# One edge tile in fifteen takes its source features from columns kept in SBUF, not from a gather

**Profile.** The page is one execution under the profiler, slowest core; times in us unless marked ns, Lnnn a source line. Parts: engine busy times, 40 slices in busy tenths (PEclk is TensorE's granted clock), DMA queues, the critical chain, the costliest instruction groups (busy, mean ns, idle before and its releaser), DMA issues.

```text
span 12854.3 us, 138414 instructions
## 1 busy us (share of the span) xinstructions
PE 7050.3 (55%) x26735; PEld 5559.8 (43%) x26735; DVE 5492.7 (43%) x13723; ACT 1285.2 (10%) x4110; POOL 9654.6 (75%) x9989
## 2 busy tenths in 40 slices
PE   5444444444444533333333333347777777777777
PEld 4444444444444533333333333335555555555555
DVE  6555555555555333333333333343333333333332
ACT  1000000000000000000000000011111111111111
POOL 5777777777777677777777777767777777777777
PEclk5555555555555555555555555555555555555555
DMA  3333333333333333333333333343333333333333
GB/s 112 88 88 88 89 88 88 88 89 88 88 88 89 105 92 92 92 92 92 92 92 92 92 92 92 92 106 87 87 86 86 87 86 87 86 86 86 87 86 93
DMA packets 980878, 1162.54 MB, mean 90 GB/s; under 512 B 504975, under 2 KB 752753, under 8 KB 980603
## 3 DMA queue, kind: packets, MB, share of 16 engines
q0 software_dynamic: 319200, 490.93, 19.9%
q1 hardware_dynamic: 661546, 671.36, 15.5%
q10 hardware_dynamic: 112, 0.04, 0.0%
HBM read 651.86 MB, written 509.46 MB: 90 GB/s over the span
## 4 chain that ended last, share of the span: by engine, by line
POOL 44%; issue 33%; DMA 12%; DVE 11%; POOLq 1%; PE 0%; DVEq 0%; ACT 0%; ACTq 0%; SPq 0%
POOL rows_ring L453 42%; DMA rows_ring<-table,src_ring 11%; DVE state_ring L979 7%; DVE rows_ring L964 3%; POOL agg L488 2%; POOLq L263 1%; DVE act_t L858 0%; PE bank L543 0%; DVEq L963 0%; PE bank L518 0%; DMA agg<-running,row_ring 0%; DMA resid<-in_x 0%; POOLq L451 0%; DMA fix_vals<-running,fix_row 0%; DMA running<-fix_vals,fix_row 0%
## 5 line engine op out<-in xcount | busy, mean ns | idle before, releaser
L453 POOL DMA_INDIRECT rows_ring<-table,src_ring x9675 | 9337.0, 965 | 3046.2 <-issue 2792.6
L598 PE MATMUL bank<-w_edge_sb,attr_ring 32*128 32x96 f32 x12900 | 3150.6, 427 | 2460.6 <-DMA attr_ring<-in_ea 2459.5
L964 DVE TENSOR_TENSOR rows_ring<-bank,rows_ring 128x480 f32<-128x480 f32 x1935 | 1272.4, 658 | 6556.3 <-DMA rows_ring<-table,src_ring 6533.8
L598 PEld LDWEIGHTS bank<-w_edge_sb,attr_ring 32*128 32x128 f32 x12900 | 2842.9, 324 | 2703.4 <-issue 2612.7
L979 DVE SCALAR_TENSOR_TENSOR state_ring<-state_ring,keep_ring,rows_ring 128x96 f32<-128x96 f32 x9675 | 3113.6, 322 | 445.3 <-DVE rows_ring L964 126.5
L616 PE MATMUL bank<-attr_ring,w_h_sb 18*96 18x512 f32 x1290 | 1297.7, 1107 | 929.6 <-DMA attr_ring<-in_ea 927.4
L606 PE MATMUL bank<-lo_hot,hi_hot 128*98 128x128 bf16 x3225 | 496.6, 319 | 2181.7 <-DVE hi_hot L958 2181.7
L629 PE MATMUL bank<-w_e_sb,hid_ring 97*128 97x96 f32 x6450 | 1579.4, 432 | 0.0
L629 PEld LDWEIGHTS bank<-w_e_sb,hid_ring 97*128 97x128 f32 x6450 | 1423.8, 329 | 178.7 <-issue 178.7
L606 PEld LDWEIGHTS bank<-lo_hot,hi_hot 128*98 128x98 bf16 x3225 | 360.5, 194 | 2337.3 <-DVE hi_hot L958 2337.1
L761 ACT ACTIVATE keep_ring<-keep_mul,far_below 128x5 f32 (+1 forms) x1290 | 385.7, 299 | 7788.5 <-DVE state_ring L979 7788.0
(11 more groups left out here) (101 smaller groups left out, 1077.5 us busy)
## 6 DMA issues: line engine op xcount, KB each, us to landing
running<-state_ring SPq DMA_DIRECT2D x1935, 240.0 KB, 2.0
rows_ring<-table,src_ring POOLq DMA_INDIRECT x9675, 2.6
attr_ring<-in_ea SPq DMA_DIRECT2D x1290, 80.0 KB, 2.2
src_ring<-in_src SPq DMA_DIRECT2D x1935, 2.5 KB, 1.7
attr_ring<-in_ea SPq DMA_DIRECT2D x645, 45.0 KB
feat_dram<-feat_t SPq DMA_DIRECT2D x42, 336.0 KB, 3.7
prev_t<-feat_dram SPq DMA_DIRECT2D x42, 336.0 KB, 3.5
table<-store SPq DMA_DIRECT2D x28, 336.0 KB, 2.4
```

Source lines behind the costliest of these rows:

```text
L453: pool.indirect_dma_start(rows_ring[:, r, c, :], None, table[k][:, :], bass.IndirectOffsetOnAxis(ap=src_ring[:, r, c:c + 1], axis=0),).the ...
L598: last = nc.tensor.matmul(term[r][:, c * D:c * D + D], attr_ring[0:DE0, r, c * P:c * P + P], w[:, :], start=True, stop=True)
L964: v.tensor_tensor(flat(rows_ring[:, r]), term[r][:, 0:BD], flat(rows_ring[:, r]), join).then_inc(combined[k], 1)
```

**Starting point.**

| item | value |
|---|---|
| median of three runs | 12,868.99 us |
| profiled execution: its span | 12,854.3 us |
| GpSimd (POOL) busy | 9,654.6 us, 75% |
| TensorE (PE) matmul busy | 7,050.3 us, 55% |
| VectorE (DVE) busy | 5,492.7 us, 43% |
| ScalarE (ACT) busy | 1,285.2 us, 10% |
| chain of work that ended last | POOL 44%, issue 33%, DMA 12%, DVE 11% |
| the chain by line | gather L453 42%, its transfer 11%, scan L979 7% |
| granted TensorE clock | 0.50 in the edge layers |

**Computes.**

```
# layers 0 and 1 (edge_attr has 32 columns)
msg = x[src] @ W_msg + edge_attr @ W_edge
agg = segment_max(msg, dst);  agg = where(isneginf(agg), 0, agg)
out = leaky_relu(agg + x @ W_root + b)
# layer 2 (edge_attr has 17 columns), x = relu(layernorm(...)) ahead of it
w   = relu(edge_attr @ W1.T + b1) @ W2.T + b2
agg = segment_sum(w * x[src], dst)
out = relu(x @ Ws.T + bs + agg @ Wn.T + bn)
```

**Change tried.** The transposed features of all nodes stay in SBUF (`feat_all`), written by the transposes of a node phase and read by the matmuls of the next. In each step, the last tile of the third batch isn't gathered. SyncE loads its 128 node numbers into one partition in four groups of 32; ScalarE (three groups) and VectorE (one group) load the numbers into registers and copy one column of `feat_all` for each into `col_rows`. In layers 0 and 1 TensorE multiplies that block by the message weights into the tile's edge term, and the scan reads it from PSUM; in layer 2 it transposes the block and VectorE copies it out.

```diff
+GROUP = 32
+ACT_GROUPS = RING
+DVE_GROUPS = P // GROUP - ACT_GROUPS
+COL_R, COL_C = RING - 1, SB - 1
+POOL_TILES = [SB - (r == COL_R) for r in range(RING)]
...
+        idx_rows = sb("idx_rows", [1, P // GROUP, GROUP], I32)
+        col_rows = sb("col_rows", [D, P])
...
-        feat_t = sb("feat_t", [D, NRING, NB * P])
-        prev_t = sb("prev_t", [D + 2, NRING, NB * P])
+        feat_all = sb("feat_all", [D + 2, NPAD])
...
+        feat_cols = feat_all[:, :].rearrange("d (p t) -> d t p", t=NT)
+
+        def node_tile(rows, i, q, c, n=1):
+
+            return feat_cols[0:rows, bass.ds((i * NRING + q) * NB + c, n), :]
+
+        def copy_columns(eng, op, kind, g):
+
+            _, cols = nc.values_load_multi_w_load_instructions(
+                idx_rows[0:1, g, :], engines=[kind], min_val=0, max_val=N - 1,
+                skip_runtime_bounds_check_because="src holds node numbers")
+            for j, col in enumerate(cols):
+                last = op(col_rows[:, g * GROUP + j:g * GROUP + j + 1], feat_all[0:D, bass.ds(col, 1)])
+            return last
...
# SyncE: a group's node numbers; in the step, and the transposed features no longer go by HBM
-                    sp.dma_start(prev_t[0:D, q, :], feat_dram[k - 1][:, node_batch_t(i, q)]
-                                 ).then_inc(prev_loaded[k][q], 16)
...
-                        sp.dma_start(feat_dram[k][:, node_batch_t(i, q)], feat_t[:, q, :]
-                                     ).then_inc(feat_stored[k][q], 16)
...
+                rows = src[g * GROUP:(g + 1) * GROUP, bass.ds((i * RING + COL_R) * SB + COL_C, 1)]
+                with nc.allow_non_contiguous_dma("one index of each lane"):
+                    sp.dma_start(idx_rows[0:1, g, :], rows.rearrange("p o -> o p")).then_inc(idx_loaded[g], 16)
...
+                            sp.wait_ge(act_copied[k], i * ACT_GROUPS + r + 1)
+                            sp.sem_inc(idx_turn, 1)
+                            load_idx(k, i + 1, r)
...
# GpSimd
-                        for c in range(SB):
+                        for c in range(POOL_TILES[r]):
...
# TensorE, layers 0 and 1
+                        if r == COL_R:
+
+                            pe.wait_ge(act_copied[k], (i + 1) * ACT_GROUPS)
+                            pe.wait_ge(dve_copied[k], (i + 1) * DVE_GROUPS)
+                            last = nc.tensor.matmul(term[r][:, COL_C * D:COL_C * D + D], col_rows[:, :],
+                                                    MSG_W[k][:, :], start=False, stop=True)
...
# TensorE, layer 2
+                    if r == COL_R:
+
+                        pe.wait_ge(act_copied[k], (i + 1) * ACT_GROUPS)
+                        pe.wait_ge(dve_copied[k], (i + 1) * DVE_GROUPS)
+                        nc.tensor.transpose(turned_ps[:, 0:D], col_rows[:, :], ident[0:D, 0:D])
...
# ScalarE, in every batch r of a step
+                        act.wait_ge(idx_loaded[r], (k * ITERS + i + 1) * 16)
+                        if not first:
+
+                            act.wait_ge(term_ready[k], (i - 1) * RING + COL_R + 1)
+                        act.sem_inc(act_turn, 1)
+                        copy_columns(act, nc.scalar.copy, mybir.EngineType.Activation, r
+                                     ).then_inc(act_copied[k], 1)
...
# VectorE, after the scan of the first batch of a step
+                            dve.wait_ge(idx_loaded[ACT_GROUPS], (k * ITERS + i + 1) * 16)
+                            if not first:
+
+                                dve.wait_ge(term_ready[k], (i - 1) * RING + COL_R + 1)
+                            dve.sem_inc(dve_turn, 1)
+                            copy_columns(dve, v.tensor_copy, mybir.EngineType.DVE, ACT_GROUPS
+                                         ).then_inc(dve_copied[k], 1)
```

More of the change, by code:

```diff
@@ L84, in gnn_program @@
         running = dram("running", [P * T + 1, D])
-        feat_dram = [dram(f"feat_dram{k}", [D, NPAD]) for k in range(3)]
         node_row_dram = dram("node_row_dram", [HI, P], I32)
@@ L167, in gnn_program @@
         tail_ps, shift_ps, whole_ps, before_ps = bank[3], bank[4], bank[5], bank[6]
+        turned_ps = bank[5]
         tr_ps = bank[0:2]
@@ L202, in gnn_program @@
         LAYERS = range(3)
-        src_loaded = [[sem(f"src_loaded_{k}_{r}") for r in range(RING)] for k in LAYERS]
-        attr_loaded = [[sem(f"attr_loaded_{k}_{r}") for r in range(RING)] for k in LAYERS]
+        src_loaded = [sem(f"src_loaded_{r}") for r in range(RING)]
+        attr_loaded = [sem(f"attr_loaded_{r}") for r in range(RING)]
         gathered = [[sem(f"gathered_{k}_{r}") for r in range(RING)] for k in LAYERS]
-        dumped = [[sem(f"dumped_{k}_{r}") for r in range(RING)] for k in LAYERS]
+        dumped = [sem(f"dumped_{r}") for r in range(RING)]
         gather_turn = sem("gather_turn")
@@ L212, in gnn_program @@
         scanned = [sem(f"batch_scanned_{k}") for k in LAYERS]
+        idx_loaded = [sem(f"column_indices_loaded_{g}") for g in range(P // GROUP)]
+        cols_kept = sem("turned_columns_kept")
+        act_turn, dve_turn, idx_turn = sem("scalar_turn"), sem("vector_turn"), sem("index_turn")
+        act_copied = [sem(f"columns_copied_by_scalar_{k}") for k in LAYERS]
+        dve_copied = [sem(f"columns_copied_by_vector_{k}") for k in LAYERS]
         state_init = [sem(f"state_init_{k}") for k in LAYERS]
@@ L243, in gnn_program @@
         root_kept = sem("root_terms_kept")
-        feat_stored = {k: [sem(f"features_stored_{k}_{q}") for q in range(NRING)] for k in (0, 1, 2)}
-        prev_loaded = {k: [sem(f"features_loaded_{k}_{q}") for q in range(NRING)] for k in (1, 2, 3)}
+        s_feat_ones = sem("feature_ones_rows_ready")
         store_ready = [sem(f"store_rows_ready_{k}") for k in PHASES]
@@ L269, in node_loop, with skewed_steps @@
                 body(i, False)
+        def skewed_steps(iters, ring, lead, follow, start=None):
+            steps = iters * ring
+            lead(0, 0, True)
+            for b in range(steps):
+                i, r = divmod(b, ring)
+                if start:
+                    start(i, r, i == 0)
+                if b + 1 < steps:
+                    lead((b + 1) // ring, (b + 1) % ring, b + 1 < ring)
+                follow(i, r, i == 0)
         def skewed_loop(eng, iters, ring, lead, follow, ahead=1, start=None):
@@ L292, in skewed_loop @@
                 body(i, False, iters - i)
-        def node_batch_t(i, q):
-            return bass.ds((i * NRING + q) * (NB * P), NB * P)
+        feat_cols = feat_all[:, :].rearrange("d (p t) -> d t p", t=NT)
[8 more added lines that the diff above has]
+            return last
         def node_cols(i, q):
@@ L314, in loads @@
                                  ).then_inc(rowidx_loaded[k][q], 16)
-                    if not first:
-                        sp.wait_ge(root_done[k], (i - 1) * NRING + q + 1)
-                    sp.dma_start(prev_t[0:D, q, :], feat_dram[k - 1][:, node_batch_t(i, q)]
-                                 ).then_inc(prev_loaded[k][q], 16)
                 def stores(i, q, first):
@@ L323, in stores @@
                         first_loads(k)
-                    if k < 3:
-                        sp.wait_ge(feat_t_ready[k], i * NRING + q + 1)
-                        sp.dma_start(feat_dram[k][:, node_batch_t(i, q)], feat_t[:, q, :]
-                                     ).then_inc(feat_stored[k][q], 16)
                     sp.wait_ge(feat_ready[2] if k == 2 else store_ready[k], i * NRING + q + 1)
@@ L356, in node_phase @@
                     sp.wait_ge(s_noderow_w, 16)
[L357 to L361, removed]
                 skewed_loop(sp, NITERS, NRING, loads, stores, ahead=NRING + 1)
             def load_src(k, b, r):
-                sp.dma_start(src_ring[:, r, :], src[:, bass.ds(b * SB, SB)]).then_inc(src_loaded[k][r], 16)
+                sp.dma_start(src_ring[:, r, :], src[:, bass.ds(b * SB, SB)]).then_inc(src_loaded[r], 16)
             def load_attr(k, b, r):
@@ L369, in load_attr, with load_idx @@
                 sp.dma_start(attr_ring[0:width, r, :], attr[:, bass.ds(b * (SB * P), SB * P)]
-                             ).then_inc(attr_loaded[k][r], 16)
+                             ).then_inc(attr_loaded[r], 16)
+            def load_idx(k, i, g):
+                rows = src[g * GROUP:(g + 1) * GROUP, bass.ds((i * RING + COL_R) * SB + COL_C, 1)]
+                with nc.allow_non_contiguous_dma("one index of each lane"):
+                    sp.dma_start(idx_rows[0:1, g, :], rows.rearrange("p o -> o p")).then_inc(idx_loaded[g], 16)
             def first_loads(k):
@@ L378, in first_loads @@
                     if k > 0:
-                        sp.wait_ge(gathered[k - 1][r], 16 * SB * ITERS)
+                        sp.wait_ge(gathered[k - 1][r], 16 * POOL_TILES[r] * ITERS)
                     load_src(k, r, r)
                     load_attr(k, r, r)
+                if k > 0:
+                    sp.wait_ge(act_copied[k - 1], ACT_GROUPS * ITERS)
```

(75 more changed lines are left out.)

**Estimate beforehand.** ScalarE's serial copies were to replace GpSimd as the bound: steps of 24.4, 24.4 and 27.4 us in the three edge layers, 215 x 76.2 + 560 = 16,943 us, forecast as 16,900 us, between 12,000 and 20,500 us.

**After the run.** New time over old: 1.0086, so slower.

The kernel after takes 12,977.83 us (median of four runs, 12,971.38 to 12,983.57), against 12,869.56 us before: a ratio of 1.0086, 95% interval 1.0074 to 1.0098. It is slower, by 0.9%, and far less so than forecast. The profiled execution spans 12,974.8 us.

The account below looks back on a forecast made before the run.

Parts of the forecast that it names:

- GpSimd bounds the edge layers, and one gather less is worth 1.25 us a step: Edge layers before the change: GpSimd's gather issue bounds; one gather of fifteen less saves 1.25 us a step, 806 us over 645.
- 96 copies take 23 us a step, at an estimated 0.24 us a column, so ScalarE becomes the bound: ScalarE in every step: register loads, address arithmetic and copies run as a serial chain, 0.24 us a column, 23 us for 96.
- The lower bound on the copy, 0.10 us by the overlap of neighbours: ScalarE's column copies: 196 ns each, neighbours overlapping by about 0.1 us, so 0.10 us a column if the sequencer is free.
- 24.4 us a step in layers 0 and 1: First two edge layers: 23 us of ScalarE copies plus 1.4 us of other work and handover make a 24.4 us step.
- Layer 2 would take 27.4 us a step, bound by ScalarE: Third edge layer: 3 us more than the others' 24.4 us, for the two activations of each batch, on ScalarE.
- The strongest way to the other side, 12,063 us, where the copies hide: Edge layers: loads and arithmetic hide under copies, ScalarE needs 13 to 16 us, GpSimd still bounds, 12,063 us; faster had 0.32.
- Keeping the features in SBUF counted as nothing: Node phases: keeping features in SBUF removes a store and a load per node batch, taken as worth nothing.
- The direction: Whole kernel: slower than before, with chance 0.65; faster had 0.32 and within 0.2% had 0.03.

**Why the prediction was right on the side and wrong on the size.**

The main cause of the measured outcome: in edge layer 2, SyncE waits for VectorE's 32 column copies before it loads the edge attributes of the next step's first batch, and this order closes a serial ring of 21.3 us a step, where a step took 18.84 us before. That cost 596.6 us, more than the 502.2 us that the missing gather gave in layers 0 and 1. Moving that load ahead of the wait, with all work kept, took the kernel from 12,977.83 to 12,371.48 us, and layer 2 from 4,647.1 to 4,042.6 us.

- *GpSimd bounds the edge layers, and one gather less is worth 1.25 us a step.* Right. Layer 1 lost 18.83 - 17.56 = 1.27 us a step. Layer 0 lost 1.06 (228.5 us over 215 steps): there GpSimd goes on issuing without longer pauses, but a gather lasts 1.019 us against 1.000 before, 0.27 us over 14 of them; why it got longer was not tried.
- *96 copies take 23 us a step, at an estimated 0.24 us a column, so ScalarE becomes the bound.* This is the step that failed. A column costs 97 ns of copy and 64 ns of register load, 0.16 us: 15.5 us for 96, an estimated 16 us a step with ScalarE's other work, below the 17.5 us of 14 gathers. The lower bound on the copy, 0.10 us by the overlap of neighbours, was already its price: 32 copies with a register address each took 3.06 to 3.15 us, 0.10 us each, so address arithmetic adds nothing that shows. The estimate left 0.14 us a column for loads and arithmetic, twice what the load took. Forecast were 24.4 us a step in layers 0 and 1, measured 18.54 and 17.56.
- *Layer 2 would take 27.4 us a step, bound by ScalarE.* It took 21.61 us, and not for that reason. With ScalarE's 96 copies cut to three there, and the queue's order kept, the kernel took 12,973.61 us, as with all 96. With VectorE's 32 copies cut to one it took 12,385.14 us.
- *The strongest way to the other side, 12,063 us, where the copies hide.* It held in layer 1, and it is what the change can give where nothing else holds: with SyncE's wait behind all attribute loads and ScalarE's copies cut as well, the kernel took 12,109.25 us. With all work kept and only SyncE's order mended, ScalarE's chain of loads, copies and activations holds layer 2 at 18.80 us a step, so that layer gains nothing over before, and the whole stays at 12,371 to 12,376 us.
- *What the prediction left out:* the new waits in SyncE's program; it priced only the engines that copy. The order matters in layer 2 alone: there TensorE makes the hidden products of the next batch before the products of the last batch of the step, so a late attribute load stops both. This reason is read from the kernel and its timeline; no run changed TensorE's order. In layer 1 SyncE waited nearly as long for VectorE's copies, 1,526 us against 1,591, and it cost nothing: GpSimd did an instruction every 1.25 us there.
- *Keeping the features in SBUF counted as nothing.* The time outside the edge layers rose by 26.1 us, 21.5 of them ahead of the first one. There VectorE now writes the two rows of ones of `feat_all`, 12,544 floats each, which takes 10.51 us after 2.65 us idle, and its setup begins 8.1 us later (at 93.1 us against 85.0). The copies into `feat_all` write one float in every 98 of a partition, and ScalarE's 512-column copy went from 577 to 1,119 ns; that this makes the 8.1 us is argued from these rows, not tested.

The direction came out as forecast, by a cause that the forecast didn't have, so it was luck; the time, 16,900 us, missed by 3,900 us.

The Trainium skill ("Runtime: NRT & Kernel Launch", section "Instruction fetch mechanics") gives about 200 ns for a register load. The loads here, from SBUF, cost 64 to 66 ns each in groups of 32; the measurement decides, and the price on the page would have misled as the estimate did.

**What to carry to other kernels.**

When work moves to idle engines, list every wait that it adds to an in-order queue, and for each what stands behind that wait: a load that another engine needs first closes a ring, whose length is a sum of latencies and shows in no engine's busy time. A wait of the queue that is harmless in one stage can be the bound in the next, and its length doesn't tell which, so read the step time by stage; here two gains and a loss added up to 0.9%. Where no row prices an operation, keep its cheap end as a case of its own with a fair chance, and put the neighbours' overlap, not their duration, in the sum.

**What the runs showed of the hardware.**

- A ScalarE copy of one column (96 partitions) is recorded as 187 ns long, but 32 of them with addresses from registers take 3.06 to 3.15 us, 96 to 98 ns each; VectorE's, recorded as 150 ns long, take 3.70 to 3.81 us, 116 to 119 ns each.
- A load of a register from SBUF costs 64 to 66 ns on ScalarE and VectorE, and it hides partly under earlier work: in layer 2, between an activation's end and the first copy, 1.28 us were left of the 2.05 us that 32 loads take.
- A write of ones to two partitions, 12,544 floats in each, took VectorE 10.51 us.
- The granted TensorE clock was 0.50 before (the 1.2 GHz level) and 1.00 after (2.4 GHz), each in all three edge layers, with TensorE 55% and 57% busy over the span. The edge products took 427 ns each at either level, so nothing of the times above is put down to it; what made it rise stays open.
